# A dynamic-time-warping kernel: the backward ring stored column by column, the early units one block later, and deviations two levels ahead

### Which function is being tuned?

```python
D = sqrt(max(aa + bb - 2 * ctx @ xn.T, 0))        # xn = layernorm(x)
R[i, j] = D[i, j] + min(R[i-1, j], R[i, j-1], R[i-1, j-1])
# backtrack from (1023, 1023) to (0, 0), argmin of (diagonal, up, left)
x = x + zeros.at[j_idx].add(ctx[i_idx])            # along the path
h = layernorm(x); h_prev = h shifted by one position
xr = mu_r * h + (1 - mu_r) * h_prev                # xk likewise, with mu_k
out = x + sigmoid(xr @ W_r.T) * (relu(xk @ W_k.T)**2 @ W_v.T)
```

### What does the change do?

The ring, its sign copy `left` and the view `both` are stored `[column][step]`: the scan and the shuffle step from column to column over 128 steps' elements, and the matmuls of the count and the signs read steps that lie side by side. Each early unit runs one block later than before (the last stays at block 1, which now has two), in TensorE's order ahead of the next stage's row sums, and the first unit's matrix is built at the end of its stage's block. The middle stage waits, batch by batch, for the added units of that batch alone; all are waited for ahead of the first normalisation. In the head, the deviations are computed two levels ahead with four buffers, and the transposes go through three PSUM banks.

```diff
 STAGE_BLOCK = [P * c // TB for c in STAGES]
-UNIT_AT = {STAGE_BLOCK[u // B] - u % B: u for u in range(EARLY)}
+UNITS_AT = {}
+for _u in range(EARLY):
+    UNITS_AT.setdefault(max(STAGE_BLOCK[_u // B] - 1 - _u % B, 1), []).append(_u)
 BUILD_AFTER = {0: 1, 2: 2, 6: 3}
...
         stat = sb("stat", [P, GT, 6])
-        mv = sb("mv", [P, 2, GT, 2])
-        sd = sb("sd", [P, 2, GT])
-        rstd = sb("rstd", [P, 2, GT])
+        mv = sb("mv", [P, 4, GT, 2])
+        sd = sb("sd", [P, 4, GT])
+        rstd = sb("rstd", [P, 4, GT])
         rrow = sb("rrow", [P, RR, W + 2])
...
         pitch = RING * (W + 2) // 2
-        ring = part(reg_b, 22720, pitch, "p (t w) -> p t w", BF16, t=RING)
-        ring_out = part(reg_b, 22720, pitch, "p (t w z) -> p t w z", FP8E4, t=RING, w=W + 2)[:, :, :, 1]
-        both = part(reg_b, 22720, 2 * pitch, "p (q t w) -> p q t w", FP16, q=2, t=RING)
+        ring = part(reg_b, 22720, pitch, "p (w t) -> p w t", BF16, t=RING)
+        ring_out = part(reg_b, 22720, pitch, "p (w t z) -> p w t z", FP8E4, t=RING, w=W + 2)[:, :, :, 1]
+        both = part(reg_b, 22720, 2 * pitch, "p (q w t) -> p q w t", FP16, q=2, t=RING)
         left = both[:, 1]
...
+        TURN_BANK = (4, 5, 7)
         TURN_X = {g: GT * (g + (g > 0)) for g in range(JT)}
...
             r = (NT - 1) % RING
-            after(pool.memset(ring[:, r, 1:W + 2], GAIN))
+            after(pool.memset(ring[:, 1:W + 2, r], GAIN))
             for b in range(B):
-                q = ring[SEG * b:SEG * b + SEG, r, W + 1:W + 2]
+                q = ring[SEG * b:SEG * b + SEG, W + 1, r:r + 1]
                 after(pool.affine_select(out=q, in_=q, compare_op=ALU.not_equal, fill=-GAIN, base=1 - SEG,
...
                 act.wait_ge(stats_ready, g + 1)
-                if g >= 2:
-                    act.wait_ge(xn_ready, GT * (g - 1))
-                act.activation(sd[:, g % 2], mv[:, g % 2, :, 1], ACT.Sqrt, bias=eps[:, 0:1]).then_inc(sd_ready, 1)
+                if g >= 4:
+                    act.wait_ge(xn_ready, GT * (g - 3))
+                act.activation(sd[:, g % 4], mv[:, g % 4, :, 1], ACT.Sqrt, bias=eps[:, 0:1]).then_inc(sd_ready, 1)
...
                 act.wait_ge(turned_in_psum, q + 1)
-                act.activation(dst, ps[4 + q % 2][:, :].rearrange("p (k t) -> p k t", k=KC), ACT.Copy)\
+                act.activation(dst, ps[TURN_BANK[q % 3]][:, :].rearrange("p (k t) -> p k t", k=KC), ACT.Copy)\
                    .then_inc(turned, 1)
...
             first_deviation(0)
+            first_deviation(1)
             take_level(0)
-            first_deviation(1)
+            first_deviation(2)
             take_rows(0)
...
             for g in range(1, JT):
-                if g + 1 < JT:
-                    first_deviation(g + 1)
+                if g + 2 < JT:
+                    first_deviation(g + 2)
                 take_level(g)
...
                 if k % 2:
-                    act.activation(left[:, at:at + n, 1:W + 1], ring[:, at - 1:at - 1 + n, 1:W + 1], ACT.Sign)\
+                    act.activation(left[:, 1:W + 1, at:at + n], ring[:, 1:W + 1, at - 1:at - 1 + n], ACT.Sign)\
                        .then_inc(left_ready, 1)
                 else:
-                    act.activation(left[:, 0:1, 1:W + 1], ring[:, RING - 1:RING, 1:W + 1], ACT.Sign)
-                    act.activation(left[:, 1:n, 1:W + 1], ring[:, 0:n - 1, 1:W + 1], ACT.Sign).then_inc(left_ready, 1)
+                    act.activation(left[:, 1:W + 1, 0:1], ring[:, 1:W + 1, RING - 1:RING], ACT.Sign)
+                    act.activation(left[:, 1:W + 1, 1:n], ring[:, 1:W + 1, 0:n - 1], ACT.Sign).then_inc(left_ready, 1)
                 act.wait_ge(cnt_in_psum, i + 1)
...
                    .then_inc(cnt_rounded, 1)
-                if k in UNIT_AT:
-                    u = UNIT_AT[k]
-                    if u % B == 0:
-                        act.wait_ge(path_in_psum, 1 + u // B)
-                        after(act.activation(path[:, :, :, :], ps[4][:, 0:2 * UC * B]
-                                             .rearrange("p (q i b) -> p q i b", q=2, i=UC), ACT.Copy))
-                        if u:
-                            act.wait_ge(early_in_psum, JT * (u - 1))
-                        for step in range(3 * UC):
-                            path_part(u, step // 3, step % 3)
+                for u in UNITS_AT.get(k, ()):
                     if u % B < B - 1 and u:
...
                             path_part(u + 1, m // 3, m % 3)
+                if k in STAGE_BLOCK[:-1]:
+                    stage = STAGE_BLOCK.index(k)
+                    act.wait_ge(path_in_psum, 1 + stage)
+                    after(act.activation(path[:, :, :, :], ps[4][:, 0:2 * UC * B]
+                                         .rearrange("p (q i b) -> p q i b", q=2, i=UC), ACT.Copy))
+                    if stage:
+                        act.wait_ge(early_in_psum, JT * (B * stage - 1))
+                    for step in range(3 * UC):
+                        path_part(B * stage, step // 3, step % 3)
...
                     act.wait_ge(xn2_ready, FT * (g - 1))
-                act.activation(sd[:, g % 2, 0:FT], mv[:, g % 2, 0:FT, 1], ACT.Sqrt, bias=eps[:, 0:1])\
+                act.activation(sd[:, g % 4, 0:FT], mv[:, g % 4, 0:FT, 1], ACT.Sqrt, bias=eps[:, 0:1])\
                     .then_inc(sd2_ready, 1)
...
             def turn(q, src):
-                if q >= 2:
-                    pe.wait_ge(turned, q - 1)
+                if q >= 3:
+                    pe.wait_ge(turned, q - 2)
                 for k in range(KC):
-                    last = pe.transpose(ps[4 + q % 2][:, P * k:P * k + P], src[:, P * k:P * k + P], ident[:, :])
+                    last = pe.transpose(ps[TURN_BANK[q % 3]][:, P * k:P * k + P], src[:, P * k:P * k + P], ident[:, :])
                 last.then_inc(turned_in_psum, 1)
...
                     last = pe.matmul(ps[k % 2][:, 0:2 * n].rearrange("p (q t) -> p q t", q=2), identb[:, :],
-                                     both[:, :, at:at + n, 1 + j], start=(j == 0), stop=(j == W - 1))
+                                     both[:, :, 1 + j, at:at + n], start=(j == 0), stop=(j == W - 1))
                 last.then_inc(cnt_in_psum, 1)
...
                 pe.sem_inc(ring_free, 1)
+                for u in UNITS_AT.get(k, ()):
+                    early_expand(u)
+                if k in UNITS_AT:
+                    busy(22, 5)
                 if k in STAGE_BLOCK:
...
                     busy(14, 5)
-                if k in UNIT_AT:
-                    early_expand(UNIT_AT[k])
-                    busy(22, 5)
...
                 for q in range(tiles):
-                    last = dve.bn_aggr(mv[:, g % 2, q], stat[:, q])
+                    last = dve.bn_aggr(mv[:, g % 4, q], stat[:, q])
                 after(last)
...
                 dve.wait_ge(sd_sem, g + 1)
-                after(dve.reciprocal(rstd[:, g % 2, 0:tiles], sd[:, g % 2, 0:tiles]))
+                after(dve.reciprocal(rstd[:, g % 4, 0:tiles], sd[:, g % 4, 0:tiles]))
                 for q in range(tiles):
-                    dve.tensor_scalar(dst[:, q], src[:, q], mv[:, g % 2, q, 0:1], rstd[:, g % 2, q:q + 1],
+                    dve.tensor_scalar(dst[:, q], src[:, q], mv[:, g % 4, q, 0:1], rstd[:, g % 4, q:q + 1],
                                       ALU.subtract, ALU.mult).then_inc(ready, 1)
...
                 col = bb[:, GT * g:GT * g + GT]
-                after(dve.tensor_tensor(bbr[:, a], rstd[:, a], rstd[:, a], ALU.mult))
-                after(dve.scalar_tensor_tensor(col, mv[:, a, :, 1], float(C), bbr[:, a], ALU.mult, ALU.mult))
+                after(dve.tensor_tensor(bbr[:, a], rstd[:, g % 4], rstd[:, g % 4], ALU.mult))
+                after(dve.scalar_tensor_tensor(col, mv[:, g % 4, :, 1], float(C), bbr[:, a], ALU.mult, ALU.mult))
                 if g >= 2:
...
                     dve.wait_ge(ring_free, NBLK - 1 - k)
-                dve.tensor_tensor_scan(ring_out[:, (t - 1) % RING, 1:W + 2], choice[:, t % RING, :],
-                                       ring[:, t % RING, 1:W + 2], ring[:, t % RING, 0:1],
+                dve.tensor_tensor_scan(ring_out[:, 1:W + 2, (t - 1) % RING], choice[:, t % RING, :],
+                                       ring[:, 1:W + 2, t % RING], ring[:, 0, t % RING:t % RING + 1],
                                        ALU.max, ALU.mult).then_inc(dve_step, 1)
...
-                dve.stream_shuffle(ring[:, (t - 2) % RING, 0:1], ring[:, t % RING, W + 1:W + 2],
+                at = (t + 1 - SKEW) % RING
+                dve.stream_shuffle(ring[:, 0, at:at + 1], ring[:, W + 1, t % RING:t % RING + 1],
                                    [SEG - 1] + list(range(SEG - 1))).then_inc(dve_step, 1)
...
             def mid(g):
-                if g == 0:
+                if g % GB == 0:
                     for h in range(2):
-                        dve.wait_ge(early_added[h], 16 * EARLY)
```

(4 more changed lines are left out.)

### What does the profiler show before the change?

The page is one execution under the profiler, slowest core; times in us unless marked ns, Lnnn a source line. Parts: engine busy times, 40 slices in busy tenths (PEclk is TensorE's granted clock), DMA queues, the critical chain, the costliest instruction groups (busy, mean ns, idle before and its releaser), DMA issues.

```text
span 1487.8 us, 21239 instructions
## 1 busy us (share of the span) xinstructions
PE 1085.4 (73%) x4573; PEld 705.7 (47%) x4590; DVE 1273.2 (86%) x9613; ACT 598.6 (40%) x926; POOL 181.9 (12%) x191
## 2 busy tenths in 40 slices
PE   6879999846634434430223799899899899999998
PEld 4663343312211113330112456455465688888887
DVE  6689999999999999999999979779582688687673
ACT  4334544334233332210011455544562355555553
POOL 4000000000000000000000011001001234443342
PEclk9888999987867666565555778878878999999999
DMA  8337654546569887463201177477467001010001
GB/s 304 41 44 131 149 131 93 114 72 122 77 159 219 233 226 158 72 179 114 77 20 32 39 178 165 98 175 177 91 149 163 1 29 58 29 58 29 22 22 43
DMA packets 199105, 159.67 MB, mean 107 GB/s; under 512 B 149152, under 2 KB 154272, under 8 KB 195904
## 3 DMA queue, kind: packets, MB, share of 16 engines
q1 hardware_dynamic: 171728, 73.61, 24.0%
q0 software_dynamic: 8048, 42.49, 12.4%
q10 hardware_dynamic: 19200, 42.21, 8.5%
HBM read 80.84 MB, written 52.28 MB: 89 GB/s over the span
## 4 chain that ended last, share of the span: by engine, by line
DVE 51%; PE 33%; ACT 10%; issue 4%; DMA 1%; SPq 0%; POOL 0%; ACTq 0%; POOLq 0%; DVEq 0%
DVE rrow L1130 18%; PE ps L1006 16%; DVE rrow L1126 10%; PE ps L963 6%; DVE reg_b L1134 4%; DVE reg_b L1138 4%; DVE reg_b L1167 4%; DVE mrow L1123 4%; PE ps L951 4%; DVE reg_b L1171 3%; PE ps L988 2%; ACT slot L711 2%; ACT work L707 2%; ACT work L709 2%; PE ps L829 1%
## 5 line engine op out<-in xcount | busy, mean ns | idle before, releaser
L1167 DVE TENSOR_TENSOR_SCAN reg_b<-reg_b 128x33 fp8e4<-128x33 bf16 x1120 | 324.8, 290 | 55.8 <-PEq L967 53.7
L1130 DVE TENSOR_TENSOR_SCAN rrow<-mrow,rrow,reg_b 128x33 f32<-128x33 f32 x1120 | 320.2, 286 | 0.0
L872 PE MATMUL ps<-reg_a,reg_b 128*128 128x512 f32 x448 | 214.2, 622 | 17.1 <-ACT reg_b L613 16.3
L963 PE MATMUL ps<-reg_b,identb 128*128 128x128 f16 (+1 forms) x576 | 129.8, 399 | 130.9 <-ACT reg_b L727 82.8
L1123 DVE TENSOR_TENSOR mrow<-rrow 128x32 f32<-128x32 f32 x1120 | 216.1, 193 | 0.6
L1171 DVE STREAM_SHUFFLE reg_b<-reg_b 128x1 bf16<-128x1 bf16 x1120 | 169.6, 151 | 0.1
L1126 DVE STREAM_SHUFFLE rrow<-rrow 128x1 f32<-128x1 f32 x1120 | 169.4, 151 | 0.2 <-issue 0.2
L963 PEld LDWEIGHTS ps<-reg_b,identb 128*128 128x128 f16 x576 | 67.8, 120 | 192.0 <-issue 51.1
L872 PEld LDWEIGHTS ps<-reg_a,reg_b 128*128 128x128 f32 x448 | 83.8, 197 | 113.8 <-issue 97.9
L626 ACT ACTIVATE reg_b<-reg_b,magic 128x2048 bf16<-128x2048 f16 (+1 forms) x18 | 35.2, 1958 | 216.1 <-DVEq L1122 201.3
L951 PE MATMUL ps<-slot 128*128 128x512 f32 x384 | 112.3, 460 | 12.3 <-ACT slot L711 9.6
(11 more groups left out here) (158 smaller groups left out, 2155.7 us busy)
## 6 DMA issues: line engine op xcount, KB each, us to landing
reg_b<-in_ctx SPq DMA_DIRECT2D x16, 1024.0 KB, 8.8
d_scratch<-reg_b ACTq DMA_DIRECT2D x64, 256.0 KB, 4.7
part_scratch<-halves ACTq DMA_DIRECT2D x32, 512.0 KB, 5.8
slot<-part_scratch POOLq DMA_DIRECT2D x16, 1024.0 KB, 10.0
reg_b<-d_scratch SPq DMA_DIRECT2D x56, 256.0 KB, 7.6
reg_a<-etmp POOLq DMA_DIRECT2D x12, 1024.0 KB, 7.1
reg_a<-reg_b POOLq DMA_DIRECT2D x12, 1024.0 KB, 8.0
choice_scratch<-reg_b ACTq DMA_DIRECT2D x16, 528.0 KB, 5.5
```

The lines of the kernel that those rows point to most:

```text
L872: pe.matmul(ps[q % 4][:, :], ctxT[n % 2][:, k, P * b:P * b + P], xnT[:, k, N * b + C * h:N * b + C * h + C], start=(k == 0), stop=False)
L963: last = pe.matmul(ps[k % 2][:, 0:2 * n].rearrange("p (q t) -> p q t", q=2), identb[:, :], both[:, :, at:at + n, 1 + j], start=(j == 0), s ...
L1130: dve.tensor_tensor_scan(rrow[:, r, 1:W + 2], mrow[:, r, :], dring[:, k % 2, t % TB, :], rrow[:, r, 0:1], ALU.min, ALU.add).then_inc(dve_s ...
L1167: dve.tensor_tensor_scan(ring_out[:, (t - 1) % RING, 1:W + 2], choice[:, t % RING, :], ring[:, t % RING, 1:W + 2], ring[:, t % RING, 0:1], ...
```

### How fast was the old version?

| | |
|---|---|
| median of 3 runs | 1489.5 us (1489.11 to 1490.06) |
| the profiled execution | 1489.5 us, span 1487.8 us |
| granted TensorE clock, mean | 0.806 of full speed |
| VectorE busy | 1273.2 us (86%) |
| TensorE busy, matmul | 1085.4 us (73%) |
| ScalarE busy | 598.6 us (40%) |
| GpSimd busy | 181.9 us (12%) |
| chain that ended last | VectorE 51%, TensorE 33%, ScalarE 10%, issue 4%, DMA 1% |

### What was predicted before the run?

The backward pass was taken as bound in turns by VectorE's serial scans and the ScalarE and TensorE loop behind them. Terms 52 - 9 + 14 = 57 us took 1489.5 to 1432 us, range 1412 to 1464.

### Did it help?

The kernel now needs 1.7% more time.

The changed kernel takes 1515.7 us (1515.4 to 1517.2) against 1489.4 us of the kernel before on the same chip: a ratio of 1.0173, 95% interval 1.0153 to 1.0193. It is slower by 26 us, where 57 us faster was forecast.

What follows compares the result with a forecast made beforehand.

Steps and rivals of the forecast that it cites:

- The step that failed: Backward scan: at nearly 9 ns for each of 33 elements, most of the cost of strided ring access was expected to hide.
- the rival to its own sum: Backward scan: strided ring read adds 60 ns to each of 1120 steps, 67 us, ending about 1499 us; chance of slower 0.11.
- The count: Backward pass, TensorE: with packed columns, a block's 32 count matmuls fall from 7.43 us to an estimated 3.8 us.
- the loop: ScalarE and TensorE work behind the backward scans: four blocks take 105.8 us, estimated 90 us after, against 83 us of scans.
- The wait of the scans: Backward scans waiting for freed ring blocks: of 53.7 us, 2 us of stall left, so 52 us off the scans.
- The end of the backward pass: After the last scan: the last count ends about 29 us behind it instead of 20, giving back 9 us.
- The head: Before the forward pass: VectorE waits 21.2 us for deviations; TensorE's work per level stays, so 14 us is gained.

### Why was the prediction wrong?

**The main cause.** The backward scan writes one byte in each of 33 columns at every one of 1120 steps. Storing the ring column by column puts these bytes 256 bytes apart, and a scan whose writes lie 16 bytes or more apart takes about 367 ns in place of 290: 77 ns x 1120 = 86 us on VectorE, which sets the end there. That is more than the 53.7 us of waiting for freed blocks that went away. With the layout alone changed in the kernel before, scans are at 367 ns and the kernel at 1510 us; with the layout alone taken back from the changed kernel, at 290 ns and 1490 us; with packed scans and a packed count at once (the count then reads the same bytes in another order, so the path is left out and the work stays), at 290 ns and 1440 us. Why writes that far apart take longer is not shown.

**The step that failed.** The forecast put the scan's own cost for the new layout at nothing, with the reason that a scan spends nearly 9 ns on each of its 33 elements, so that most of the cost of strided access would hide. 290 ns divided by 33 need not be a rate at which elements pass. The same engine takes 193 ns for 32 elements and 202 ns for 64 in operations of two tensors:

```profile
L1123 DVE TENSOR_TENSOR mrow<-rrow 128x32 f32<-128x32 f32 x1120 | 216.1, 193 | 0.6
L1134 DVE TENSOR_TENSOR reg_b<-rrow 128x64 fp8e5<-128x64 f32 x560 | 113.1, 202 | 0.0
```

So most of the time of these does not depend on the elements; for the scan, which no run has at another length, this stays likely and not shown. What is shown is that nothing of the cost hid: 77 ns over 33 elements is 2.3 ns each, more than the 1.8 ns of the matmul's strided read, by which the forecast had priced a slower scan as the rival to its own sum. That rival was nearly right in its place and its size (60 ns a step, 67 us, about 1499 us in all); it was given a chance of 0.11, with nothing in the trace to show that the scan bears strides. It was also put down to the read, and the read costs nothing: with reads 128 bytes apart and packed writes a scan takes 289 ns.

**The count.** Forecast 3.8 us for 32 matmuls in place of 7.43, without its working; measured 3.6 us where the granted clock is 0.50 and 1.8 us where it is 1.00. Right, at the slower clock. (Four blocks of scans, against which the loop was held, are 84 us by the forecast's own numbers, 256 steps of 0.3276 us, and not 83; the sum doesn't depend on it.)

**The wait of the scans.** That the packed count and the later units would take all but 2 us of the 53.7 us of waiting was right: with packed scans, a packed count and the rest of the change, 0.3 us is left and the scans run for 366.6 us. In the changed kernel itself the slow scans leave no wait either, but that proves nothing, since the loop has 26 us a block there instead of 21. With the ring stored step by step and everything else of the change kept, 42.1 us of waiting stay and the kernel takes 1490.5 us, as before: without the packed count, the later units bring nothing. How much the packed count would remove without them was not run.

**The end of the backward pass.** Forecast: the last count ends 29 us behind the last scan in place of 20, a loss of 9 us. With the ring stored step by step and the rest of the change kept, so with the count as slow as before, something like it happens: the last count ends 32 us behind the last scan, and the row sums start 41.0 us behind it in place of 26.0, which eats the 12 us that the scans had gained. With packed scans and a packed count it ends at 1088.4 us, 17 us behind, so the lateness did not pile up. But the DMA behind it takes 9.2 us in place of 1.65, and the row sums start 30.7 us after the last scan's start in place of 26.0: a loss of 5 us by another way. With the ring alone turned, and one unit in block 1, this DMA takes 1.64 us. In the changed kernel GpSimd issues the addition of the last unit's second half and a load of 1 MB 4 us ahead of it, and the DMA engines are 93% busy while it runs, against 18% with the ring alone turned and 21% before. That these transfers hold it up fits this and is not shown: no run moves them.

**The head.** Forecast 14 of the 21.2 us that VectorE waited for deviations; measured 1.6 us at the start of the forward scans. Even that is little against the spread: with the old head they start at 84.4 us, and at 87.5 us with the ring alone turned; with the new one at 82.2 to 83.9 us. The wait only changed its name, to the two buffers of the split squares, 18.9 us. With four buffers there the forward pass starts 5.5 us earlier, at 77.3 us, and then the deviations are late again, by 14.4 us. So 14 us were not there in this form. The forecast left 7 us for TensorE's own work; by the waits, it is the turn-taking of ScalarE and TensorE that sets the pace of the levels, but no run changes that.

Without the slow scan the forecast would have been near: with packed scans and packed count the kernel takes 1439.8 us, 52 us less than the kernel before on the same chip, against 57 forecast. That is partly luck: the head gave about 12 us less than forecast, while the end of the backward pass cost 4 us less and the waits gave 2 us more. The mechanism of the gain was there; its price was left out of the sum.

### What carries over to other kernels?

When a buffer has a writer on the critical path and a reader off it, cost the new layout at the writer first, and separately for reads and writes: a probe that gives each block of the loop another form of access settles it in one run. A time per element that comes from dividing a short instruction by its elements is no slack in which a cost can hide. A wait taken from an in-order engine is worth only the distance to the next wait on the same engine; look which one would end last then.

### What did the runs show of the hardware?

VectorE's scan of 33 elements reads 2-byte elements up to 128 bytes apart at no cost (289 to 295 ns), and writes 1-byte elements up to 8 bytes apart at almost none (298 ns), but 16 bytes apart and more at about 2.3 ns for each element (360 to 368 ns, with no growth from 16 to 256 bytes). TensorE's read of a moving operand does pay: 128 columns of 2 bytes, 68 bytes apart, take 232 ns (7.43 us for 32 matmuls, at a granted clock of 0.50 as well as in stretches at 0.60 and 0.72), and side by side 113 ns at 0.50 (1.2 GHz) and 56 ns at 1.00 (2.4 GHz).

The Trainium skill, on the page "SBUF — State Buffer", section "Specifications (TRN2)", gives lines of 16 bytes that need two hits each for full bandwidth. On the scan's writes the runs agree: two hits at 8 bytes (298 ns), one at 16 (368 ns). On its reads they don't: one hit in each line costs nothing (294 ns at 16 bytes).

The next instruction in the queue shows the cost a second time: the one-element shuffle behind such a scan is recorded with 218 ns in place of 151, with operands that did not change. The step grew by 77 ns (0.327 to 0.404 us), not by 77 + 67: in both kernels the shuffle's record starts 0.21 us after the start of its scan, so most of it lies beside the scan.
